# Column sums of two blocks taken together in every second slot

### What is the reference?

```python
def step(h, _):
    h = h + 0.01 * jnp.tanh(h)
    h = h * jax.nn.sigmoid(h)
    h = _layernorm(h, ln_w, ln_b)          # mean and variance over the 256 features, eps 1e-5
    h = jnp.einsum('bsc,dc->bsd', h, W) + b
    return (h, None)
x, _ = jax.lax.scan(step, x, None, length=N_ITERS)   # N_ITERS = 30
```

### What was edited?

In odd slots TensorE now makes the column sums of block i - 3 and of block i - 2, one behind the other, into two halves of the same bank. One transpose (128x256), one square of means, one subtract, one epsilon add and one power (128x8) then serve both blocks. Even slots have no column sums and no power; the pre-adds of SiLU now lag by 2 and fall in even slots. The spread of factors still lags by 4 for every block.

```diff
+        def ends_pair(q, i):
+            return i % 2 == 1 and lagged(q, 2)
...
-                if adds_silu(i - 1):
+                if adds_silu(i - 2):
...
-            def rstd_of(q, i, b, r, g):
-                nc.gpsimd.tensor_tensor(vstep[:, r, :], stats_of(r, 16), mean2[:, r, :], ALU.subtract).then_inc(s_v, 1)
...
-                nc.gpsimd.tensor_tensor(rstep[:, g, :], vstep[:, r, :], mhalf[:, :], ALU.pow).then_inc(s_rs, 1)
+            def rstd_of_pair(q, i):
+                even = vstep[:, 0:GT]
+                wait_block(pool, s_sumT, q, 2)
+                wait_block(pool, s_m2, q, 2)
+                nc.gpsimd.tensor_tensor(vstep[:, :], stats_of(16), mean2[:, :], ALU.subtract).then_inc(s_v, 2)
+                wait_block(pool, s_v, q, 2)
+                nc.gpsimd.tensor_tensor(even, even, eps4[:, :], ALU.add).then_inc(s_ve, 2)
+                wait_block(pool, s_ve, q, 2)
+                wait_block(pool, s_fac, q, NG + 1)
+                at = (i - 3) % UNROLL
+                nc.gpsimd.tensor_tensor(rstep[:, at:at + 2, :].rearrange("p r b -> p (r b)"), vstep[:, :], mhalf[:, :], ALU.pow).then_inc(s_rs, 2)
...
                 if lagged(q, 5):
                     low_part(q, 5, (i - 5) % NG)
-                if lagged(q, 1):
+                if lagged(q, 2):
                     add_silu(q, i)
-                if lagged(q, 2):
-                    rstd_of(q, i, 2, (i - 2) % 2, (i - 2) % NG)
+                if ends_pair(q, i):
+                    rstd_of_pair(q, i)
...
-                nc.vector.transpose(stats[:, r, :], psS).then_inc(s_sumT, 1)
+                nc.vector.transpose(stats[:, :], psS).then_inc(s_sumT, 2)
...
-                if lagged(q, 2):
+                if ends_pair(q, i):
+                    column_sums(q, i, 3, (i - 3) % 2, (i - 3) % NG)
                     column_sums(q, i, 2, (i - 2) % 2, (i - 2) % NG)
                 if lagged(q, 4):
-                    spread_factors(q, 4, (i - 4) % 2, (i - 4) % NG)
+                    spread_factors(q, 4, (i - 4) % 2, (i - 4) % UNROLL)
```

More of the change, by code:

```diff
@@ L51, in gnn_ffn_kernel @@
     B = GT * P
+    UNROLL = 2 * NG
     PA = 96
@@ L132, in gnn_ffn_kernel @@
         zero_col = sb("zero_col", [128, 1])
-        stats = sb("stats", [128, 2, 128])
+        stats = sb("stats", [128, 2 * 128])
         pair = sb("pair", [128, B])
-        mean2 = sb("mean2", [128, 2, GT])
-        vstep = sb("vstep", [128, 2, GT])
-        rstep = sb("rstep", [128, NG, GT])
+        mean2 = sb("mean2", [128, 2 * GT])
+        vstep = sb("vstep", [128, 2 * GT])
+        rstep = sb("rstep", [128, UNROLL, GT])
         lnb_mat = sb("lnb_mat", [128, KC, P])
@@ L147, in gnn_ffn_kernel @@
         wsum = sb("wsum", [P, NT])
-        mhalf = sb("mhalf", [128, GT])
+        mhalf = sb("mhalf", [128, 2 * GT])
         eps4 = sb("eps4", [128, GT])
@@ L155, in gnn_ffn_kernel @@
         psF = ps[:, 4:6, :]
-        psS = ps[:, 6, 0:128]
+        psS = ps[:, 6, 0:2 * 128]
         psQ = ps[:, 7, 0:B]
@@ L238, in gnn_ffn_kernel @@
         K_END = K_LAST + NG
-        UNROLL = 2 * NG
         FOLDED = KC + 3 + 4 * KC
@@ L297, in neigh_bank, with stats_of, blocks_since_added @@
             return BANK[t // GT] + t % GT
-        def stats_of(r, row):
-            return stats[:, r, :].rearrange("p (b y) -> p b y", y=32)[:, :, row]
+        def stats_of(row):
+            return stats[:, :].rearrange("p (b y) -> p b y", y=32)[:, :, row]
+        def ends_pair(q, i):
+            return i % 2 == 1 and lagged(q, 2)
+        def blocks_since_added(q, i):
+            if isinstance(q, int) and q < NG:
+                return q + 1 if q == 2 else 4
+            return 6 if i % UNROLL == 2 else 4
         RUNS = [(0, BODIES, 2)]
@@ L369, in _ @@
                 pool.wait_ge(s_var, g + 1)
-                nc.gpsimd.tensor_tensor(rstd[:, rows], var[:, rows], mhalf[0:P, :], ALU.pow).then_inc(s_rec0, 1)
+                nc.gpsimd.tensor_tensor(rstd[:, rows], var[:, rows], mhalf[0:P, 0:GT], ALU.pow).then_inc(s_rec0, 1)
                 pool.wait_ge(s_rec0, 2 * g + 1)
@@ L392, in layer_step @@
                     pool.wait_ge(s_pool, g + 2)
-                    nc.gpsimd.tensor_tensor(norm[:, rows_of(g)], ssq[:, rows_of(g)], mhalf[0:P, :], ALU.pow).then_inc(s_norm, 1)
+                    nc.gpsimd.tensor_tensor(norm[:, rows_of(g)], ssq[:, rows_of(g)], mhalf[0:P, 0:GT], ALU.pow).then_inc(s_norm, 1)
                 if 1 <= g <= NG:
@@ L396, in layer_step @@
                     pool.wait_ge(s_var, NG + n + 1)
-                    nc.gpsimd.tensor_tensor(rstd[:, rows_of(n)], var[:, rows_of(n)], mhalf[0:P, :], ALU.pow).then_inc(s_rstd1, 1)
+                    nc.gpsimd.tensor_tensor(rstd[:, rows_of(n)], var[:, rows_of(n)], mhalf[0:P, 0:GT], ALU.pow).then_inc(s_rstd1, 1)
                     pool.wait_ge(s_rstd1, 2 * n + 1)
@@ L409, in add_silu @@
             def add_silu(q, i):
-                if adds_silu(i - 1):
+                if adds_silu(i - 2):
                     for c in range(KC):
[L413 to L417, removed]
-            def rstd_of(q, i, b, r, g):
-                wait_block(pool, s_sumT, q, b)
-                wait_block(pool, s_m2, q, b)
-                nc.gpsimd.tensor_tensor(vstep[:, r, :], stats_of(r, 16), mean2[:, r, :], ALU.subtract).then_inc(s_v, 1)
[L423 to L429, removed]
-                nc.gpsimd.tensor_tensor(rstep[:, g, :], vstep[:, r, :], mhalf[:, :], ALU.pow).then_inc(s_rs, 1)
+                        wait_block(pool, s_silu[c], q, 2)
+                    wait_block(pool, s_sum2, q, 5)
+                    nc.gpsimd.tensor_tensor(pair[:, :], sT[:, (i - 2) % NG, 0, :], sT[:, (i - 2) % NG, 1, :], ALU.add).then_inc(
+                        s_sp, blocks_since_added(q - 2, i - 2))
+            def rstd_of_pair(q, i):
[9 more added lines that the diff above has]
+                nc.gpsimd.tensor_tensor(rstep[:, at:at + 2, :].rearrange("p r b -> p (r b)"), vstep[:, :], mhalf[:, :], ALU.pow).then_inc(s_rs, 2)
             def low_part(q, b, g):
@@ L538, in square_rows, with square_means @@
                     nc.scalar.activation(sqT[:, (i - 1) % 2, :, :], sT[:, (i - 1) % NG, :, :], ACT.Square).then_inc(s_sq, 1)
[L540 to L543, removed]
+            def square_means(q):
+                wait_block(act, s_sumT, q, 2)
+                wait_block(act, s_v, q, 4)
+                nc.scalar.activation(mean2[:, :], stats_of(0), ACT.Square).then_inc(s_m2, 2)
             def slot(q, i):
@@ L551, in slot @@
                     silu_chunk(q, i, 1)
-                if lagged(q, 2):
-                    square_means(q, 2, (i - 2) % 2)
+                if ends_pair(q, i):
+                    square_means(q)
                 if lagged(q, 1):
@@ L782, in factors, with sums_to_columns @@
                     [128, KC, 4 * GT, PJ])
[L784 to L788, removed]
-                nc.vector.transpose(stats[:, r, :], psS).then_inc(s_sumT, 1)
+            def sums_to_columns(q):
+                wait_block(dve, s_sum2, q, 2)
+                wait_block(dve, s_m2, q, 4)
+                wait_block(dve, s_v, q, 4)
+                nc.vector.transpose(stats[:, :], psS).then_inc(s_sumT, 2)
             def normalize(q, b, r, g):
@@ L817, in slot @@
                     nc.vector.memset(psS, 0.0).then_inc(s_sums0, 1)
-                if lagged(q, 2):
-                    sums_to_columns(q, 2, (i - 2) % 2)
+                if ends_pair(q, i):
+                    sums_to_columns(q)
                 if lagged(q, 0):
@@ L1002, in column_sums @@
                 wait_block(pe, s_sq, q, b)
-                wait_block(pe, s_sumT, q, b + 1)
+                wait_block(pe, s_sumT, q, 4)
                 silu = [(sT[:, g, c, :], 0, None) for c in range(KC)]
@@ L1016, in column_sums @@
                     for j in range(GT):
-                        o = psS[32 * j:32 * j + 32, :].rearrange("p (b y) -> p b y", y=32)[:, :, 0:PJ]
+                        o = psS[32 * j:32 * j + 32, (i - b) % 2 * 128:((i - b) % 2 + 1) * 128].rearrange("p (b y) -> p b y", y=32)[:, :, 0:PJ]
                         mm = nc.tensor.matmul(o, ones_c[:, row, :], nodes[:, j, :, :],
```

### Where does the old version spend its time?

The page is one execution under the profiler, slowest core; times in us unless marked ns, Lnnn a source line. Parts: engine busy times, 40 slices in busy tenths (PEclk is TensorE's granted clock), DMA queues, the critical chain, the costliest instruction groups (busy, mean ns, idle before and its releaser), DMA issues.

```text
span 1380.9 us, 33259 instructions
## 1 busy us (share of the span) xinstructions
PE 1210.0 (88%) x10912; PEld 862.6 (62%) x10913; DVE 1003.6 (73%) x1934; ACT 770.5 (56%) x1533; POOL 1129.1 (82%) x1245
## 2 busy tenths in 40 slices
PE   0788887788778879589999999999999999999998
PEld 0777776777677768445555555555555555555557
DVE  7444433333333336779999999999999999999987
ACT  4100000000000003879999999999999999999982
POOL 4777777777777773599999999999999999999996
PEclk9655555555555557799999999999999999999999
DMA  8333333333333330000000000000000000000003
GB/s 241 104 108 105 106 106 105 108 105 106 106 105 108 105 106 20 1 2 2 0 0 0 0 0 0 0 0 0 0 0 0 0 0 0 0 0 0 0 1 94
DMA packets 24244, 63.64 MB, mean 46 GB/s; under 512 B 7561, under 2 KB 9268, under 8 KB 24150
## 3 DMA queue, kind: packets, MB, share of 16 engines
q0 software_dynamic: 18816, 51.41, 13.1%
q1 hardware_dynamic: 4894, 10.72, 2.7%
q10 hardware_dynamic: 442, 0.65, 0.2%
HBM read 56.33 MB, written 6.41 MB: 45 GB/s over the span
## 4 chain that ended last, share of the span: by engine, by line
PE 41%; POOL 28%; issue 14%; DVE 11%; ACT 2%; DMA 1%; POOLq 1%; DVEq 0%; ACTq 0%
POOL gath L383 21%; PE ps L977 21%; PE ps L1018 8%; PE ps L837 6%; POOL pair L415 4%; PE ps L892 3%; DVE iota_f L805 2%; POOL gath L435 2%; DVE gath L774 2%; DVE work L793 2%; ACT numT L523 1%; DVE gath L799 1%; DMA x_sb<-in_x_dram 1%; POOL x_sb L406 1%; PE ps L942 1%
## 5 line engine op out<-in xcount | busy, mean ns | idle before, releaser
L383 POOL DMA_INDIRECT gath<-ln_scratch,idx x392 | 371.4, 947 | 125.6 <-issue 119.9
L435 POOL TENSOR_TENSOR gath<-work,iota_f 128x896 f16<-128x896 f32 x210 | 397.8, 1894 | 31.3 <-DVE iota_f L805 31.3
L892 PE MATMUL ps<-onehot,gath 128*128 128x64 f32 x1568 | 335.9, 399 | 96.2 <-DVE onehot L683 64.3
L892 PEld LDWEIGHTS ps<-onehot,gath 128*128 128x128 f32 x1568 | 326.3, 310 | 116.7 <-DVE onehot L683 77.4
L977 PE MATMUL ps<-iota_f,w 128*128 128x448 f16 x1624 | 376.0, 354 | 0.0
L511 ACT ACTIVATE gath<-ps,bcol 128x448 f32<-128x448 f32 x406 | 254.0, 626 | 74.0 <-PE ps L977 74.0
L486 ACT COPY lnT<-ps 128x224 f32<-128x224 f32 x28 | 9.7, 345 | 454.4 <-PE ps L837 454.4
L523 ACT ACTIVATE numT<-gath,bcol 128x448 f32<-128x448 f32 x406 | 246.8, 657 | 0.0
L430 POOL TENSOR_TENSOR rstep<-vstep,mhalf 128x4 f32<-128x4 f32 x210 | 212.0, 1010 | 30.1 <-POOL vstep L422 19.6
L977 PEld LDWEIGHTS ps<-iota_f,w 128*128 128x128 f16 x1624 | 159.6, 98 | 115.2 <-issue 2.7
L805 DVE TENSOR_TENSOR iota_f<-numT,ps 128x896 f16<-128x896 f32 x210 | 225.1, 1072 | 0.0
(11 more groups left out here) (125 smaller groups left out, 1079.8 us busy)
## 6 DMA issues: line engine op xcount, KB each, us to landing
gath<-ln_scratch,idx POOLq DMA_INDIRECT x392, 2.8
ln_scratch<-work SPq DMA_DIRECT2D x7, 448.0 KB, 5.7
x_sb<-in_x_dram SPq DMA_DIRECT2D x7, 384.0 KB, 7.8
out_dram<-x_sb SPq DMA_DIRECT2D x7, 384.0 KB
x_sb<-in_x_dram ACTq DMA_DIRECT2D x7, 60.0 KB, 8.5
out_dram<-x_sb SPq DMA_DIRECT2D x7, 60.0 KB
w_raw<-in_L_gnn_W_self_dram SPq DMA_DIRECT2D x1, 256.0 KB, 11.6
w_raw<-in_L_gnn_W_neigh_dram SPq DMA_DIRECT2D x1, 256.0 KB, 11.8
```

Of the source, the lines that this page charges most:

```text
L383: nc.gpsimd.indirect_dma_start(out=gath[:, r, :], out_offset=None, in_=ln1_dram[:, :], in_offset=bass.IndirectOffsetOnAxis(ap=idx[:, r:r + ...
L435: nc.gpsimd.tensor_tensor(loT[:, g, :, :], hnT[:, g, :, :], hiT[:, g, :, :], ALU.subtract).then_inc(s_lo, 1)
L892: mm = nc.tensor.matmul(psB[:, j % 2, c * W:(c + 1) * W], rows, onehot[:, j % 2, h, :], start=(h == 0), stop=(h == 1))
```

### How long did it take before?

| what | value |
|---|---|
| PE, DVE, ACT, POOL busy, us from 900 to 1180 (280 us) | 277.62, 265.34, 254.43, 255.97 |
| granted TensorE clock from 900 to 1180 | 1.00 of full speed |
| sum with tanh, VectorE (L774), mean | 1052 ns |
| multiply to float32, VectorE (L793), mean | 1070 ns |
| add of squares, VectorE (L799), mean | 610 ns |
| multiply to the high part, VectorE (L805), mean | 1072 ns |
| low part, GpSimd (L435), mean | 1894 ns |
| power, GpSimd (L430), 128x4, mean | 1010 ns |
| variance subtract (L422), epsilon add (L427), GpSimd, mean | 197, 200 ns |
| pre-add of SiLU, GpSimd (L415), 45 of 210 slots, mean | 1139 ns |
| chain from 900 to 918 us: products, sums, pre-add, spread, issue | 34.7%, 13.7%, 12.8%, 9.7%, 9.5% |

### What happened to the run time?

New time over old: 1.0531, so slower.

The kernel after takes 1453.49 us, the median of 5 runs (1449.17 to 1454.42), against 1379.37 us for the kernel before in the same comparison: a ratio of 1.0531, 95% interval 1.0506 to 1.0557. It is slower by 74 us, where 42 were forecast.

What follows compares the result with a forecast made beforehand. TensorE was taken as nearly the limit, but added latency around the loop would make a pair 7.8 us instead of 7.4. Over 105 pairs that is 42 us, and 1377 + 42 was given as 1418 us, range 1366 to 1442.

Steps and rivals of the forecast that it cites:

- TensorE is nearly the limit and two blocks take 7.4 us: Recurrence: TensorE work about 7.25 us per two blocks against 7.4 taken; at most some 0.2 us per pair to win.
- the removed instructions lie on engines whose time counts for little: Recurrence: the change removes work on VectorE (perhaps 0.15 us per pair), ScalarE and GpSimd, but no matmul.
- the spread of the even block waits for the power by more than 1 us per pair: TensorE reaches the spread after 2.85 us; factors ready some 4.4 us after the high part; wait over 1 us per pair.
- the power's cost goes by columns: GpSimd: a power of 4 columns takes 1.01 us, so 8 columns take about 1.8 us.
- the size of the loop: Recurrence: power, spread, product, two sums, transpose, VectorE's work, low part; about 7.8 us per pair, 0.4 more than 7.4.
- 1377 + 42: Whole kernel: 1377 us plus 42 us of added loop time over 105 pairs, given as about 1418 us.
- part of the wait comes back because VectorE runs ahead: Recurrence: part of TensorE's wait of over 1 us per pair is recovered as VectorE runs ahead meanwhile; no separate size.
- the pre-adds leave the slots with a power and this helps: GpSimd: a pre-add no longer shares a slot with a power, which helps; pre-adds hold 12.8% of the chain.
- The strongest way to the other side: GpSimd: 8-column power costs hardly more than 4; pair about 7.25 us, kernel about 1362 us; chance of faster 0.22.

### Why was the prediction right in kind and wrong in size?

**Main cause.** The change put latency into a circle of waits on several engines and left no engine as the limit. Two things lengthen it. The column sums of both blocks stand on TensorE between the spread of the even block and that of the odd one, with the next products behind them. And the even block's factors come only with a power of 8 columns, 1.64 us instead of 1.01, in the one slot that they have left. Without pre-adds the pairing costs 81 us: 1448.3 us for the paired kernel against 1367.2 us for the unpaired one. Putting the even block's sums back into the even slot brought the paired one to 1410.6 us, and giving the even block its own power of 4 columns as well brought it to 1375.8 us. So the two are worth 38 and 35 us, 73 of the 81. At 1375.8 us it is no slower than the kernel before with its pre-adds (ratio 0.9964, interval 0.9953 to 0.9975).

**That TensorE is nearly the limit and two blocks take 7.4 us** was right: 7.38 us over 14 blocks, of which the durations in TensorE's chain come to about 7.25. That the removed instructions lie on engines whose time counts for little fits the runs: with both lengthenings undone and the wide transpose, square and subtract kept, the kernel is still no faster than the unpaired one without pre-adds. The busy times do not show it. VectorE's fell from 265.34 to 247.07 us in 280 us, but fewer pairs fit into that time; per pair it is 7.0 us before and 7.15 after.

**That the spread of the even block waits for the power by more than 1 us per pair** was nearly right: from 640 to 1400 us TensorE's matmuls waited 86.3 us in 94 waits, 0.92 us each. The turn from 908 to 925 us shows 1.31 and 0.56 us for the two chains in turn, and 1.75 and 1.00 us for the weight load ahead of them.

**That the power's cost goes by columns** was nearly right: 8 columns took 1.64 us, where 1.8 were assumed. From 1.01 to 1.64 is 0.16 us per column and about 0.4 that does not depend on them. The Trainium skill, GPSIMD Engine Reference, section Elementwise — side-by-side cycle accounting, says that GpSimd needs about 2.6 cycles per element for a tensor_tensor. With the 1.2 GHz of that page's example that is an estimate of 2.2 ns per column; the low part of 896 columns took 1.89 us here, 2.1 ns per column, which agrees. A column of the power costs some 75 times that.

**The step that failed is the size of the loop: 7.8 us per pair were forecast, 8.10 measured,** a loss of 0.72 us per pair instead of 0.4. The loop was listed as one power, spread, product, two sums, transpose, VectorE's work and low part. With the durations of the kernel before, and the subtract and epsilon add that go with the power, these terms add up to 12 to 13 us. That is neither 7.8 us for one pair nor twice that for two, so the 7.8 does not follow from its terms, and that it lies within 0.3 us of the measured 8.10 is luck. The trace shows the chain passing TensorE twice (spread, products, two sums, second spread, products: 7.3 us), then tanh (0.7), VectorE (3.9) and GpSimd (4.2): 16.18 us for two pairs, and two such chains alternate. What was left out is the second spread with the second products (2.9 us) and the tanh on ScalarE (0.7 us), on which VectorE's sum waits; with them the terms come to about 16 us. The price of the power is not the error, as it was forecast too high. From the saving of 0.4 to the time there is a slip of 1 us as well: 1377 + 42 is 1419, not 1418.

**That part of the wait comes back because VectorE runs ahead** was the same mistake seen from the other side. VectorE did not run ahead. It sat idle for 86.0 us in all ahead of the transposes, which need sums that stand behind the late spread on TensorE, and its next sum starts 0.11 us after a tanh whose products stand behind both spreads. GpSimd waited 153.3 us for the high part.

**That the pre-adds leave the slots with a power and this helps** is not borne out. Without any pre-add the kernel before takes 1367.2 us (ratio 0.9899), 14 us less; the kernel after moves from 1453 to 1448 us. So they were a cost where they held 12.8% of the chain of waits from 900 to 918 us and 7.0% of it from 900 to 1180 us, and count for little where the circle sets the time.

**The strongest way to the other side**, in which the pair falls to about 7.25 us, would have needed a power of 8 columns at the price of 4, which the trace refutes. It would hardly have been enough either: with the even block's factors ready after a power of 4 columns, the odd block's power behind it and the rest as in the kernel after, the kernel took 1429.8 us.

What stays open: the paired kernel with both lengthenings undone is 8.6 us above the unpaired one (1375.8 against 1367.2 us, both without pre-adds); no run takes this rest apart. Most of it is in the steady part, where a pair takes 7.39 us against 7.32, and there the chain of the paired kernel still leaves TensorE for 18% of the time (900 to 1180 us), while that of the unpaired one does not leave it.

### What carries over to other kernels?

Where engines in order pass work round in a ring, count the waiting time of each value as well as the work: combining two blocks saves a part of the fixed costs (0.35 us of 1.99 for the power here), but the first block now waits for the second at the combined steps. Follow the chain until it comes back to the same instruction, however many slots that takes, and divide by the slots; a turn that seems to close in one pair may close in two. And a slot of slack given to one wait is taken from the next when the ring has a fixed number of blocks: with the factors one slot later the kernel took 1521.8 us, and the products waited for the low part instead.

### What did the runs show of the hardware that was not expected?

GpSimd's power of 128x8 took 1.64 us and two of 128x4 took 1.99 us together, so joining saves only 0.35 us. A transpose of 128x256 from the sums' bank took 450 ns against 307 for 128x128: there joining saves 0.16 us of 0.61.
